# Transformer kernel on 8 cores: the first bias store of layer 1 in two halves, and the fourth layer's end as one block

## What was changed

Three parts. First, the first head's bias rows are stored in two halves, each behind the copy that made it; the first half is loaded back behind its own store, the second at the end of ScalarE's list in that block. Layer 1's FFN products stand at other steps, two instead of four of the first kind ahead of step 0, and two queries are loaded at other places. GpSimd waits for both halves before it overwrites the rows.

```diff
+    def store_first_bias(self, queue, half):
+        us = slice(4 * half, 4 * half + 4)
+        queue.dma_start(self.rel["bias_rows"][0][:, us, :], self.bias_rows[0][:, us, :])\
+            .then_inc(self.bias_stored[0] if half else self.first_stored, 16)
+
...
-            if n == 1:
-                act.wait_ge(self.side_freed, 2)
-                self.store_bias(act, 0)
-        act.wait_ge(self.bias_stored[0], 16)
-        for half in range(2):
-            self.load_first_skewed(act, half)
+            if n < 2:
+                act.wait_ge(self.side_freed, n + 1)
+                self.store_first_bias(act, n)
+        act.wait_ge(self.first_stored, 16)
+        self.load_first_skewed(act, 0)

...
         up_bank = [turned_bank[0], turned_bank[1]], [turned_bank[0], out_bank]
-        ffn_steps = {-1: ["up 0 0", "up 0 1", "up 0 2", "up 0 3"], 0: ["up 1 0"], 1: ["up 1 1"], 2: ["up 1 2", "down 0 0"],
-                     3: ["up 1 3"], 4: ["down 0 1"], 5: ["down 0 2"], 6: ["down 0 3"], 7: ["down 1 0"], 8: ["down 1 1"],
-                     9: ["down 1 2"], 10: ["down 1 3"]}
+        ffn_steps = {-1: ["up 0 0", "up 0 1"], 0: ["up 0 2"], 1: ["up 0 3"], 2: ["up 1 0"], 3: ["up 1 1"],
+                     4: ["up 1 2"], 5: ["up 1 3"], 6: ["down 0 0"], 7: ["down 0 1", "down 0 2"], 8: ["down 0 3"],
+                     9: ["down 1 0"], 10: ["down 1 1"], 11: ["down 1 2"], 12: ["down 1 3"]}
         block = ctx.enter_context(nc.Block())

...
                 rows = bias_rows[head % NR]
+                if head == 0:
+                    pool.wait_ge(early.first_stored, 16)
                 pool.wait_ge(bias_stored[head % 2], 16 * (head // 2 + 1))
                 after(pool, bias_spread, 2 * head)
                 nc.gpsimd.tensor_copy(first_bias[:, :], rows[:, :, 0]).then_inc(bias_spread, 1)
...
+                    if n == (10, 13)[g]:
                         ffn_sum(g)
...
                     early.keep_turn(act, g, w["l1_gamma"][:, 0:1], w["l1_beta"][:, 0:1])
+                act.wait_ge(early.bias_stored[0], 16)
+                early.load_first_skewed(act, 1)
                 act.wait_ge(early.ffn_turn_kept, NC)
```

```diff
         own_xnT = c.sb(ctx, "l3_own_xnT", [P, NQ], F32)
         heads_out = c.sb(ctx, "l3_heads_out", [QT * BLOCK, P // BLOCK, P], F32)
         attention_own_phase(c, w, wT, a, own_xnT, heads_out)
-        project_own_phase(c, "l3_out", heads_out, w["l3_o"][:, :], w["l3_bo"])
-        experts(c, w, wT, own_xnT)

...

             def queries():
                 pe.wait_ge(own_kept, 1)
+                ex.logits(front_bank)
...
-            for n in range(TILES, TILES + SUM - FOLD + 1):
-                if n > TILES and n % QT == 0:
-                    pe.wait_ge(head_done, (n - SUM) // QT)
-                head_sums(n)
-                weighted(n)
+            head_sums(TILES)
+            weighted(TILES)
+            ex.turn_mix(pe)
+            pe.wait_ge(probs_ready, TILES - 1)
+            ex.expand(pe, 0)
+            ex.expand(pe, 1)
+            pe.wait_ge(probs_ready, TILES)
+            ex.expand(pe, 2)
+            weighted(TILES + 1)
+            pe.wait_ge(head_done, HB - 2)
+            head_sums(TILES + 2)
+            weighted(TILES + 2)
+            ex.spread_mix(pe, 0)
+            ex.expand(pe, 3)
+            ex.spread_mix(pe, 1)
+            pe.wait_ge(head_done, HB - 1)
+            head_sums(TILES + 4)
+            ex.spread_mix(pe, 2)
+            ex.expand(pe, 4)
+            ex.turn_heads(pe, head_done)
+            ex.expand(pe, 5)
+            ex.project(pe)
+            ex.spread_mix(pe, 3)
+            for m in range(6, ex.FK):
+                ex.expand(pe, m)
+                if m - 2 < EK:
+                    ex.spread_mix(pe, m - 2)
+            ex.contract(pe)

...
+                dve.wait_ge(q_high, 2)
+                ex.keep_logits(front_bank)
                 for x, width in ((1, VW), (0, QW)):
                     dve.wait_ge(q_high, 2)
...
+                if n == 4:
+                    ex.route_peak(dve)
+                if n == 6:
+                    ex.route_share(dve)
+                if n == 8:
+                    ex.route_compare(dve)
+                if n == 10:
+                    ex.route_rank(dve)
+                if n == 12:
+                    ex.route_weigh(dve)
+                if n == 14:
+                    ex.route_split(dve)
             turn(TILES - 1)
-            for n in range(TILES, TILES + SUM - FOLD + 1):
-                finish(n)
-            dve.wait_ge(head_done, HB)
+            finish(TILES)
+            ex.multiply(dve, 0)
+            finish(TILES + 2)
+            ex.multiply(dve, 1)
+            finish(TILES + 4)
+            for m in range(2, ex.FK):
+                ex.multiply(dve, m)
+                if m == 5:
+                    ex.keep_projected(dve)
+            ex.residual(dve)

         @block.scalar
...
-                keep_out(n)
+                if n == 5:
+                    ex.route_exp(act)
+            keep_out(TILES)
+            ex.keep_mix(act)
+            for m in range(3):
+                ex.light(act, m)
+            keep_out(TILES + 2)
+            ex.light(act, 3)
+            ex.light(act, 4)
+            ex.keep_heads(act)
+            for m in range(5, ex.FK):
+                ex.light(act, m)
+            ex.light_gate(act)
```

```diff
+    def route_peak(self, dve):
+        nc, scores, stat = self.nc, self.scores, self.stat
+        dve.wait_ge(self.route, 1)
+        nc.vector.tensor_reduce(stat[:, :], scores[:, :, :], AX.X, ALU.max).then_inc(self.route, 1)
+        dve.wait_ge(self.route, 2)
+        nc.vector.tensor_tensor(scores[:, :, :], scores[:, :, :], self.spread(stat), ALU.subtract).then_inc(self.route, 1)
+
+    def route_exp(self, act):
+        act.wait_ge(self.route, 3)
+        self.nc.scalar.activation(self.scores[:, :, :], self.scores[:, :, :], ACT.Exp).then_inc(self.exped, 1)
+
+    def route_share(self, dve):
+        nc, scores, stat = self.nc, self.scores, self.stat
+        dve.wait_ge(self.exped, 1)
+        nc.vector.tensor_reduce(stat[:, :], scores[:, :, :], AX.X, ALU.add).then_inc(self.route, 1)
+        dve.wait_ge(self.route, 4)
+        nc.vector.reciprocal(stat[:, :], stat[:, :]).then_inc(self.route, 1)
+        dve.wait_ge(self.route, 5)
+        nc.vector.tensor_tensor(scores[:, :, :], scores[:, :, :], self.spread(stat), ALU.mult).then_inc(self.route, 1)
+
...
+    def turn_mix(self, pe):
+        pe.wait_ge(self.once, 2)
+        pe.wait_ge(self.route, 20)
+        for j in range(QT):
+            last = self.nc.tensor.matmul(self.c.psum[0:NPART * EROW, 7, j * P:(j + 1) * P], self.mix_parts[:, j, :, :],
+                                         self.ident[:, :], start=True, stop=True)
+        last.then_inc(self.mix_turned, 1)
+
+    def keep_mix(self, act):
+        act.wait_ge(self.mix_turned, 1)
+        self.nc.scalar.activation(self.mixT[:, :], self.c.psum[0:NPART * EROW, 7, 0:NQ], ACT.Copy).then_inc(self.mix_kept, 1)
+
+    def expand(self, pe, m):
+
+        n, wg, wu, _ = self.chunk(m)
+        bank = self.c.psum[0:n, m % 4, :]
+        after(pe, self.lit_used, m - 3)
+        self.nc.tensor.matmul(bank[:, 0:NQ], wg, self.xnT[:, :], start=True, stop=True)
+        self.nc.tensor.matmul(bank[:, NQ:2 * NQ], wu, self.xnT[:, :], start=True, stop=True).then_inc(self.up, 1)
+
+    def spread_mix(self, pe, m):
+
+        if m == 0:
+            pe.wait_ge(self.mix_kept, 1)
+        after(pe, self.hidden_ready, m - 1)
+        self.nc.tensor.matmul(self.c.psum[:, self.MIX_BANKS[m % 2], 0:NQ], self.w["owner"][:, m * P:(m + 1) * P].bitcast(BF16),
+                              self.mixT[:, :], start=True, stop=True).then_inc(self.mix_spread, 1)
+
+    def light(self, act, m):
+
+        n = self.chunk(m)[0]
+        act.wait_ge(self.up, m + 1)
+        after(act, self.hidden_ready, m - 3)
+        self.nc.scalar.activation(self.lit[m % 4][0:n, :], self.c.psum[0:n, m % 4, 0:NQ], ACT.Silu).then_inc(self.lit_ready, 1)
+
+    def multiply(self, dve, m):
+
+        nc, n, lit = self.nc, self.chunk(m)[0], self.lit[m % 4]
+        up = self.c.psum[0:n, m % 4, NQ:2 * NQ]
+        dve.wait_ge(self.lit_ready, m + 1)
+        if m < EK:
+            nc.vector.tensor_tensor(lit[:, :], up, lit[:, :], ALU.mult).then_inc(self.lit_used, 1)
+            dve.wait_ge(self.lit_used, m + 1)
+            dve.wait_ge(self.mix_spread, m + 1)
+            nc.vector.tensor_tensor(self.hidden[m], self.c.psum[:, self.MIX_BANKS[m % 2], 0:NQ], lit[:, :], ALU.mult)\
+                .then_inc(self.hidden_ready, 1)
+        else:
+            nc.vector.tensor_tensor(self.hidden[m][0:n, :], up, lit[0:n, :], ALU.mult).then_inc(self.hidden_ready, 1)
+
+    def turn_heads(self, pe, head_done):
+        rows = QT * BLOCK
+        pe.wait_ge(head_done, HB)
+        for a in range(P // BLOCK):
+            last = self.nc.tensor.transpose(self.c.psum[:, 5, a * rows:(a + 1) * rows], self.heads_out[:, a, :],
```

(71 more changed lines are left out.)

235 lines of the change are left out of this document (81 added, 154 removed).

## The program it belongs to

```python
# layer 1
logits = einsum('bhqd,bhkd->bhqk', q, k) + einsum('bhqd,qkd->bhqk', q, embK[idx])
y = silu(h @ w1 + fc1_bias) @ w2 + fc2_bias          # FFN
# layer 3
pos = _relative_shift(einsum('bihd,jhd->bhij', q + v_bias, p))
attn = softmax((content + pos) * scale)
head = einsum('bhij,bjhd->bihd', attn, v) @ Wo + bo
scores = softmax(x @ gate_w.T)
topk_w, topk_i = top_k(scores, 2); topk_w = topk_w / (topk_w.sum(-1) + 1e-20) * 2.5
g = silu(einsum('td,edf->etf', x, w_gate)) * einsum('td,edf->etf', x, w_up)
y = einsum('te,etd->td', combine, einsum('etf,efd->etd', g, w_down)) + shared_mlp(x)
```

## Baseline

| | us |
|---|---|
| median of 3 runs | 861.24 (858.36 to 862.44) |
| profiled execution, its own time | 851.8 |
| span of its slowest core | 850.1 |
| TensorE busy | 749.8 (88% of the span) |
| VectorE busy | 609.1 (72%) |
| ScalarE busy | 567.6 (67%) |
| GpSimd busy | 293.0 (34%) |

### Its profile

How to read it: one execution, slowest core, us unless ns; L and a number is a source line. 1 busy time by engine, 2 the same in 40 slices (tenths; PEclk the granted TensorE clock), 3 DMA queues, 4 the chain that set the end, 5 groups by cost and what they waited for, 6 DMA issues and landing times. The chain is left out here.

```text
span 850.1 us, 18259 instructions; the slowest of 8 cores (842.2 to 850.1 us)
## 1 busy us (share of the span) xinstructions
PE 749.8 (88%) x6665; PEld 434.3 (51%) x6665; DVE 609.1 (72%) x1063; ACT 567.6 (67%) x1129; POOL 293.0 (34%) x468
## 2 busy tenths in 40 slices
PE   3699999999997468999999999999669869999857
PEld 1463333333334235555655556555437647777645
DVE  3578878878843849788878888894257748888833
ACT  4748778778786445789879988987545535555421
POOL 1450000000000534455445644542010257777300
PEclk9899999999999669899999999999969979999959
DMA  2311433554300175776577667652000142221000
GB/s 59 103 49 38 146 113 113 173 160 124 98 16 1 44 220 151 169 215 192 161 204 219 179 174 231 185 142 58 1 25 10 39 111 65 59 58 56 17 1 7
DMA packets 118850, 88.96 MB, mean 105 GB/s; under 512 B 22433, under 2 KB 106377, under 8 KB 118761
## 3 DMA queue, kind: packets, MB, share of 16 engines
q1 hardware_dynamic: 112521, 84.93, 35.0%
q10 hardware_dynamic: 6240, 2.87, 1.4%
HBM read 56.18 MB, written 31.23 MB: 103 GB/s over the span
## 5 line engine op out<-in xcount | busy, mean ns | idle before, releaser
L1380 DVE TENSOR_REDUCE l_att_negmax<-psum 128x1 f32<-128x1024 f32 x128 | 156.7, 1225 | 46.3 <-PE psum L1288 46.1
L1436 ACT ACTIVATE l_att_probsT<-psum 128x512 f32<-128x512 f32 x256 | 148.7, 597 | 39.7 <-PE psum L1310 38.0
L848 DVE TENSOR_REDUCE l_att_negmax<-psum 128x1 f32<-128x1024 f32 x128 | 156.8, 1225 | 4.4
L893 ACT ACTIVATE l_att_probsT<-psum 128x512 f32<-128x512 f32 x156 | 94.1, 606 | 13.6 <-PE psum L722 13.2
L1310 PE MATMUL psum<-l_att_qb,l_att_kb 75*128 75x512 bf16 x256 | 97.5, 384 | 0.5 <-ACT l_att_probsT L1436 0.3
L846 DVE TENSOR_TENSOR psum<-psum,l_att_bias 128x256 f32<-128x256 f32 (+1 forms) x128 | 52.5, 410 | 41.4 <-PE psum L698 36.4
L1326 PE MATMUL psum<-l_att_probsT,l_att_v 128*32 128x256 f32 x1024 | 81.6, 391 | 0.3 <-issue 0.2
L1288 PE MATMUL psum<-l_att_ka,l_att_qa 72*128 72x512 bf16 x256 | 76.5, 380 | 0.6 <-ACT l_h L1113 0.6
L2643 ACT ACTIVATE l_probs<-psum,l_negmax 128x1024 f32<-128x1024 f32 x32 | 35.7, 1114 | 57.3 <-DVE l_negmax L2522 57.3
L905 ACT ACTIVATE l_att_windows<-psum,l_att_negmax 128x256 f32<-128x256 f32 (+1 forms) x128 | 60.2, 470 | 10.3 <-DVE l_att_negmax L848 10.2
L713 PE MATMUL psum<-ident,l_att_windows 128*128 128x128 f32 x256 | 59.1, 292 | 4.2 <-ACT l_att_probsT L893 2.4
(11 more groups left out here) (406 smaller groups left out, 1620.5 us busy)
## 6 DMA issues: line engine op xcount, KB each, us to landing
l_att_bias<-l_bias_scratch SPq DMA_DIRECT2D x30, 512.0 KB, 7.0
l_band_scratch<-l_att_windows SPq DMA_DIRECT2D x128, 80.0 KB, 4.1
l_att_band<-l_band_scratch SPq DMA_DIRECT2D x16, 512.0 KB, 5.2
l_bias_scratch<-l_att_bias_rows SPq DMA_DIRECT2D x15, 512.0 KB, 5.9
l_bias_scratch<-l_fill SPq DMA_DIRECT2D x8, 384.0 KB
l_band_scratch<-l_fill SPq DMA_DIRECT2D x8, 384.0 KB
l_att_qa<-l_q_dram SPq DMA_DIRECT2D x16, 144.0 KB
l_att_ka<-l_k_dram SPq DMA_DIRECT2D x16, 144.0 KB
```

Of the source, the lines that this page charges most:

```text
L848: nc.vector.tensor_reduce(negmax[head % 2][:, u:u + 1], flat, AX.X, ALU.max, negate=True).then_inc(maxed, 1)
L893: nc.scalar.activation(probsT[n % NP][:, half * CH:(half + 1) * CH], turned_bank[half], ACT.Exp).then_inc(probs_ready[half], 1)
L1380: nc.vector.tensor_reduce(negmax[j][:, u:u + 1], score_bank[s % 2].rearrange("p a n -> p (a n)"), AX.X, ALU.max, negate=True).then_inc(max ...
L1436: nc.scalar.activation(probsT[s % NP][:, h * CH:(h + 1) * CH], turned_bank[h], ACT.Exp).then_inc(probs_ready[h], 1)
```

## Timing with the edit

Run time went down by 1.2%.

The changed kernel takes 847.86 us (844.56 to 853.07, 4 runs) against 860.25 us (858.36 to 862.44) for the kernel before: ratio 0.9881, 95% interval 0.9837 to 0.9926. By the ratio it is 1.2% or 10.2 us faster (the two medians lie 12.4 us apart); 845 us with a range of 839 to 853 was forecast. In some executions of most of these kernels four of the cores run at a lower clock and the time is up to 7% longer; the ratios leave these out.

The account below looks back on a forecast made before the run. The prediction saw the end bound by TensorE's waits and lower rate behind serial scores, projection, router and experts. Its terms, 17 - 2 - 0.5 + 2 = 16.5 us (1.9%), gave 845 us, range 839 to 853.

Parts of the forecast that it names:

- The end gains 17 us: End of layer 3: TensorE starts the expert chunks at about 804, contraction stays 6.53 us, end at about 833, 17 us less.
- The router's 4 us of VectorE work in the steps cost 1.5 to 2 us: Layer 3's attention steps: VectorE has only 0.51 us idle in about 3.4 us, so 1.5 to 2 us come off.
- The beginning of layer 1's attention comes 2.5 us sooner: Layer 1's attention start: half store lets the bias load go out at about 304.3; 2.5 us taken, 2 counted.
- The logits cost 0.5 us: The router's logits: 0.5 us comes off the gain at the end.
- The strongest way to a slower kernel: VectorE sets the pace in both places: end gains nothing, steps cost 5 us, 866 us; slower given 0.02.

Follow-up runs that it names:

- run 10: Not a label of a run: the words are part of "single cores run 10 us longer where their clock is lower".

## Afterwards

### Why the prediction was right and where it was wrong

The forecast was 845 us from a sum of 16.5 us; the time is 847.86 us against 860.25 us, 10.2 us by the ratio of 0.9881. That it lies 3 us from the forecast is in part luck, since two of the four terms of the sum were wrong by about 5 and 6 us, both to the same side. What makes the kernel faster is the end of layer 3: from the start of the last maximum of its attention to the last addition of the residual it takes 26.3 us instead of 44.2 us, mean of 8 cores, 17.9 us less. Of these, 11.2 us are given back in front of it: 6.8 us in layer 3's steps and 4.4 us in the first steps of layer 1's attention.

- *The end gains 17 us, as TensorE begins the chunks right behind the last scores, works through at the full clock, and the contraction stays as it is.* Right. The first expert product starts 1.1 us behind the start of the last maximum (18.9 us before), the granted clock is 1.00 where it was 0.50, and the contraction is 6.53 us in both. With the router's operations put back behind the last step this stretch takes 31.1 us, so 13.1 of the 17.9 us belong to the joined blocks and the overlap, and 4.8 us to the router's absence. How the 13.1 us divide among the waits, the clock and the new buffers was not tried.

- *The router's 4 us of VectorE work in the steps cost 1.5 to 2 us, as VectorE has 0.51 us idle in a step.* This step failed. The steps grew by 6.8 us, 5.6 of them between the maxima of steps 4 and 18, where the pieces stand. The price of an operation was taken from where it had stood, behind the attention, with GpSimd idle: 0.28 us for a comparison. Among the steps it took 1.98 us, beside a GpSimd product of 1.95 us, and three more took 1.6 to 1.8 us (core 1); each ends with the GpSimd operation that was running. With the same 19 operations in nine pieces at odd steps, where GpSimd is idle for 1.5 us, they took 0.15 to 0.29 us and the 14 steps from 4 to 18 took 49.74 us, exactly as in the kernel without a router among them. So not the work cost but the wait for GpSimd. Of the spreading as it was made, 5.6 us are lost in the steps for 4.8 us won at the end: with the router put back behind the last step the steps and the end together are 1.6 us shorter than in the changed kernel (0.8 us of it ahead of step 4, where no piece stands), and with it in GpSimd's idle time they are 5.8 us shorter.

- *The beginning of layer 1's attention comes 2.5 us sooner by the halved store and by two FFN products instead of four ahead of the first scores; 2 us of it count.* This step failed too, and it is the largest error: 2 us were counted as a gain, and the measured sum is a loss of 4 us. Counted from the end of layer 0, the load of the first half does go out 1.5 us sooner and the bias is filled 3.2 us sooner, but the first scores need the keys of head 0 as well, whose load goes out no sooner: TensorE waits 2.3 to 5.1 us for them on the 8 cores, and the first bias addition is 0.4 us sooner. In the trace before, the 11.44 us that VectorE is idle ahead of this addition are put down to TensorE's scores and not to the bias, and no wait for keys shows, since four products stood in front of those scores. Worse, the products that moved into the steps and the later load of the exponential table cost 4.4 us until the first exponential of the turned scores; the interval behind step 6 is 3.3 us or more instead of 1.6 us, with TensorE waiting 1.82 us for a window behind the table load. With the products, their sums, the table load and the first exponential at their old steps the stretch is 22.7 us instead of 26.7 us. With only the four first products ahead of step 0 again it stays at 27.1 us: the first two steps are short, but TensorE, without products in them, then has the lower clock in the steps behind them (0.50 where the changed kernel has 1.00, core 1), so that run does not tell what the clock costs. By the intervals the largest piece is the step with the table load, 1.8 us (1.3 us when the 0.5 us that the step of its old place is shorter are taken off); the first two steps give 1.3 us and the step with two products 0.8 us. The load, the products' places and the clock were not tried one by one.

- *The logits cost 0.5 us.* From layer 1's last exponential to the first maximum of layer 3 it is 91.1 us instead of 90.6 us on the mean, of the right size but within what this stretch differs between kernels that have the logits (90.3 to 91.1 us). Of the 6.8 us of layer 3's steps, 1.4 us are lost in steps 0 to 2, ahead of the router's first piece, which the forecast had not; there TensorE waits longer for the load of head 1's keys (1.5 us instead of 0.4 us on core 1), and why it comes later is open.

- *The strongest way to a slower kernel, that the end gains nothing and the steps cost 5 us.* Its second half came true, with 6.8 us; its first did not.

The terms as measured sum to 17.9 - 6.8 - 0.5 + 0.4 - 4.4 = 6.6 us, mean of the cores in one execution of each kernel; the timed runs show 10.2 us. The two executions are part of the reason: that of the changed kernel is the slowest of its four (mean span of its cores 842.1 us, in the others 837.5 to 840.4 us), and that of the kernel before, 851.8 us, is faster than its four timed ones (858.36 to 862.44 us). Part of what the first steps of layer 1 lose comes back later: from the first to the last exponential of the turned scores the median core needs 259.95 us in the changed kernel and 258.25, 257.9 and 258.25 us in the three other kernels that keep its FFN products from step 2 on, and 261.1, 261.15 and 260.4 us in the kernel before and the two with all of them at its steps, so 2.3 us less with the new ones. With this the sum would be 8.9 us, an estimate that puts a median beside means. Why it comes back was not tried, and the other 1.3 us are not attributed: the slowest core sets the time, and single cores run 10 us longer where their clock is lower.

### What to carry to other kernels

Price a small VectorE operation where it will stand and not where it stood: look at what GpSimd does at that moment, and put operations with two inputs in SBUF, and small casts and additions of a constant, into its idle time, where here the router's 19 operations cost nothing and the same ones in six pieces elsewhere cost 5.6 us. When a wait is shortened, look for the transfer that was hidden behind it, here the keys behind the bias, before counting the gain; an experiment that removes a wait in one place can move the lower clock to another, so read the clock of each stretch before drawing the conclusion. Where blocks follow one another at the end of a kernel with TensorE at the lower clock, look at joining them: here the waits and the lower clock went together, and 13.1 of 44.2 us with them.

### What the runs showed of the hardware

- A VectorE operation on two numbers a partition (the addition of 1e-20, one input in SBUF) also took 1.61 us: it began at 739.55 us, 0.31 us behind a GpSimd product of 1.90 us, and ended with it at 741.16 us. Placed in GpSimd's idle time it took 0.17 us. On cores 4 and 5 a cast of 128x16 numbers took 1.75 us beside that product, and 0.18 us in the idle time. Reductions and reciprocals took 0.12 to 0.29 us beside it on all cores. The transpose between two SBUF tiles takes 1.23 us, beside GpSimd's work as without it (all 32 steps, 8 cores).
- GpSimd's product itself was hardly slowed: 1.93 to 1.96 us beside the router's 128x128 operations, 1.88 to 1.91 us elsewhere.
- Where TensorE waited 1.8 us (the table load) or 1.6 us (the router behind the last step), the 6 us from there show a mean granted clock of 0.72, so for a part of them the lower of the levels 0.50 and 1.00. The 16 products behind the table load's wait of 1.82 us took 2.03 us on core 1 and 3.37 us on core 0: the same wait is followed by the lower clock on one core and not on another.
